# The first bias of 64 experts, added on TensorE by a table of blocks by experts

**Trace summary.** The page is one execution under the profiler, slowest core; times in us unless marked ns, Lnnn a source line. Parts: engine busy times, 40 slices in busy tenths (PEclk is TensorE's granted clock), DMA queues, the critical chain, the costliest instruction groups (busy, mean ns, idle before and its releaser), DMA issues. The chain is left out here.

```text
span 1066.4 us, 16485 instructions
## 1 busy us (share of the span) xinstructions
PE 725.2 (68%) x4499; PEld 546.4 (51%) x4502; DVE 639.2 (60%) x1760; ACT 313.0 (29%) x600; POOL 311.6 (29%) x290
## 2 busy tenths in 40 slices
PE   0556478898969889788984588534399979993000
PEld 0443256476556565565762166221398969893000
DVE  4345988787867887687879777856721111115111
ACT  0222044263343352442630244112133323331000
POOL 0045550000000000000000057740277537733774
PEclk9977767997987889879978587855556565656555
DMA  2953400100001000000010000010133334432111
GB/s 55 377 103 69 68 3 1 21 2 21 1 0 20 0 0 20 1 0 0 0 79 0 1 17 24 26 34 0 26 106 106 108 83 105 109 99 79 36 34 38
DMA packets 80753, 49.93 MB, mean 47 GB/s; under 512 B 54592, under 2 KB 73408, under 8 KB 79552
## 3 DMA queue, kind: packets, MB, share of 16 engines
q1 hardware_dynamic: 72512, 40.99, 14.6%
q0 software_dynamic: 8192, 8.40, 2.9%
HBM read 17.87 MB, written 23.10 MB: 38 GB/s over the span
## 5 line engine op out<-in xcount | busy, mean ns | idle before, releaser
L499 POOL DMA_INDIRECT xs_dram<-xn_all,x_rows x128 | 128.4, 1003 | 568.2 <-DVEq L1228 529.8
L721 PEld LDWEIGHTS outp<-xn,ering 128*128 128x128 f32 x1024 | 141.7, 205 | 23.2 <-issue 5.0
L1274 DVE TENSOR_TENSOR ering<-outp,idx_all 128x64 f32<-128x64 f32 x256 | 40.3, 218 | 163.4 <-PE outp L894 163.0
L721 PE MATMUL outp<-xn,ering 128*128 128x65 f32 x1024 | 136.1, 282 | 1.1 <-ACT ering L548 0.6
L894 PE MATMUL outp<-moe_w,ht 128*128 x512 | 114.8, 401 | 16.3 <-DVEq L1264 8.3
L765 PE MATMUL wide<-ffn_wd,ht 128*128 128x512 f32 x256 | 122.2, 629 | 0.0
L894 PEld LDWEIGHTS outp<-moe_w,ht 128*128 128x128 f32 x512 | 106.5, 308 | 24.0 <-issue 23.9
L639 ACT ACTIVATE ht<-wide,moe_b 128x128 f32<-128x128 f32 x256 | 73.0, 368 | 150.0 <-PE wide L688 146.3
L688 PE MATMUL wide<-ering,moe_w 128*128 128x128 f16 x768 | 96.2, 300 | 10.9 <-DVEq L1221 5.1
L535 ACT ACTIVATE xt<-trp 128x512 f16<-128x512 f16 (+1 forms) x56 | 34.2, 656 | 230.0 <-PE trp L677 230.0
L677 PE MATMUL trp<-ident,xs 128*128 128x128 f16 x384 | 37.9, 264 | 93.3 <-DVEq L1021 58.4
(11 more groups left out here) (195 smaller groups left out, 1075.1 us busy)
## 6 DMA issues: line engine op xcount, KB each, us to landing
xs_dram<-xn_all SPq DMA_DIRECT2D x8, 1024.0 KB, 15.3
ys_dram<-ering SPq DMA_DIRECT2D x64, 128.0 KB
idx_all<-idx_dram SPq DMA_DIRECT2D x8, 512.0 KB, 5.2
h_all<-in_L_ffn_W SPq DMA_DIRECT2D x8, 512.0 KB, 7.1
idx_all<-in_L_ffn_b SPq DMA_DIRECT2D x1, 2048.0 KB, 7.0
xs_dram<-xn_all,x_rows POOLq DMA_INDIRECT x128, 2.1
out<-h_all SPq DMA_DIRECT2D x8, 256.0 KB, 2.6
ering<-xs_dram SPq DMA_TRANSPOSE x64
```

What stands on the lines that cost most here:

```text
L499: pool.indirect_dma_start(out=xs_dram[half][:, :], out_offset=bass.IndirectOffsetOnAxis(ap=x_rows[half][:, k, t:t + 1], axis=0), in_=xn_al ...
L721: last = pe.matmul(outp[s][:, n * W65:(n + 1) * W65], ering[:, i % 4, n * P:(n + 1) * P], xn[s][:, m, :], start=(m == 0 and n == 0), stop= ...
```

**Old kernel.**

- time, median of 3: 1067.11 us (1067.05 to 1067.19)
- the profiled execution's own time: 1068.32 us
- its span: 1066.4 us
- TensorE: matmuls, weight loads busy: 68%, 51%
- VectorE, ScalarE, GpSimd busy: 60%, 29%, 29%
- first matmuls of the mixture's groups: 779.7 to 959.0 us
- from 820 to 860 us: TensorE matmuls, weight loads, ScalarE busy: 38.82, 36.89, 14.19 of 40 us
- granted TensorE clock, whole span; 820 to 860 us: 0.729; 0.54

**Computes.**

```python
logits = xf @ Wr + br
topk_logits, topk_idx = jax.lax.top_k(logits, TOP_K)
gates = jax.nn.softmax(topk_logits, axis=1)
combine = jnp.zeros((T, E), xf.dtype).at[jnp.arange(T)[:, None], topk_idx].add(gates)
for e in range(E):
    h = jax.nn.relu(xf @ W1[e] + b1[e])
    y = h @ W2[e] + b2[e]
    out = out + combine[:, e:e + 1] * y
```

**Change tried.** The bias no longer enters with the relu. Setup splits it into bfloat16 parts, two in one tile of 128 partitions (high part in the first 64, next part in the last 64) and the third in another. `route` makes a table of 0 and 1: row e (and e + 64) has a 1 for each block of expert e. For a group, TensorE first multiplies the parts with four columns of that table, each repeated 128 times, into all 512 columns of the PSUM bank, in two matmuls; the twelve matmuls with the first weights then add to that. ScalarE takes one relu of 512 columns with no bias and loads no expert numbers.

```diff
         moe_w1 = sb("moe_w1", [P, PARTS, EX, HID2], BF16)
-        moe_b1 = sb("moe_b1", [HID2, EX])
+        moe_b1s = sb("moe_b1s", [P, HID2], BF16)
+        moe_b1l = sb("moe_b1l", [P, HID2], BF16)
+        block_of = [sb(f"block_of{k}", [P, BLOCKS], BF16) for k in range(HALVES)]
+        expert_p = sb("expert_p", [P, 1])
         moe_w2 = sb("moe_w2", [HID2, EX, D])
...
         ssm_w1f = ering[:, 2, 0:P]
-        moe_b1r = ering[0:EX, 3, 0:HID2]
+        moe_b1f = ering[:, 3, 0:HID2]
         moe_w1f = h_all[:, TH:, :].rearrange("p t d -> p (t d)")[:, 0:STAGE_E * HID2]
...
 
-        N_SETUP_LOADS = 27
+        N_SETUP_LOADS = 28
         TURNED = (3, 2, 2, 2)
...
                 (ssm_bc[:, 0, :], a["L1_attn_Bm"]), (ssm_bc[:, 1, :], a["L1_attn_Cm"]),
-                (moe_wrf[0:D, :], a["L1_ffn_Wr"]), (moe_wrf[D:P, :], a["L1_ffn_Wr"]), (moe_b1r, a["L1_ffn_b1"]), (moe_br[:, :], bcast_rows(a["L1_ffn_br"], P)),
+                (moe_wrf[0:D, :], a["L1_ffn_Wr"]), (moe_wrf[D:P, :], a["L1_ffn_Wr"]), (moe_b1f[0:EX, :], a["L1_ffn_b1"]), (moe_b1f[EX:P, :], a["L1_ffn_b1"]), (moe_br[:, :], bcast_rows(a["L1_ffn_br"], P)),
                 (ffn_wg[:, :, :], a["L0_ffn_Wg"].rearrange("(c p) e -> p c e", p=P)),
...
         def _(act):
-            act.wait_ge(setup_t, 5)
+            act.wait_ge(setup_t, 4)
             act.activation(emb_t[:, :], trp[0][:, 0:P], ACT.Copy).then_inc(setup_c, 1)
             act.activation(tok_wt[:, :], trp[0][:, P:P + D], ACT.Copy).then_inc(setup_c, 1)
             act.activation(ssm_w1f, trp[0][:, 2 * P:3 * P], ACT.Copy).then_inc(setup_c, 1)
-            act.activation(moe_b1[:, :], trp[0][:, 3 * P:3 * P + EX], ACT.Copy).then_inc(setup_c, 1)
             act.wait_ge(w_loaded, 16 * N_SETUP_LOADS)
...
                     u = g.place()
-                    es = experts(act, half, g)
                     act.wait_ge(hb_mm, g + (half * GROUPS + 1))
-                    for j, e in enumerate(es):
-                        last = act.activation(hbt[u][:, j * P:(j + 1) * P], wide[u][:, j * P:(j + 1) * P], ACT.Relu,
-                                              bias=moe_b1[:, bass.ds(e, 1)])
-                    last.then_inc(hb_ready, 1)
+                    act.activation(hbt[u], wide[u][:, :], ACT.Relu).then_inc(hb_ready, 1)
 
...
             pe.transpose(trp[1][:, 0:D], ssm_w2[:, :], ident[0:D, 0:D]).then_inc(setup_t, 1)
-            pe.transpose(trp[0][:, 3 * P:3 * P + EX], moe_b1r, ident[0:EX, 0:EX]).then_inc(setup_t, 1)
             pe.wait_ge(setup_c, 2)
             for k in range(2):
                 pe.matmul(outp[k][:, 0:D], emb_t[k * D:(k + 1) * D, :], tok_wt[k * D:(k + 1) * D, :],
                           start=True, stop=True).then_inc(table_mm, 1)
             pe.wait_ge(table_ready, 1)
-            pe.wait_ge(setup_c, 4)
+            pe.wait_ge(setup_c, 3)
             pe.wait_ge(setup_done, 1)
...
                 pe.wait_ge(eb_ready, half + 1)
-                pe.matmul(outp[0][0:1, 0:BLOCKS], eb[:, :], ident[:, 0:BLOCKS], start=True, stop=True).then_inc(expert_mm, 1)
+                pe.matmul(outp[0][:, 0:BLOCKS], eb[:, :].to_broadcast([P, P]), ident[:, 0:BLOCKS], start=True, stop=True).then_inc(expert_mm, 1)
 
...
                     es = held[u] = experts(pe, half, g)
+                    mine = block_of[half][:, g.at(GROUP)]
+                    pe.matmul(wide[u][:, :], moe_b1s[:, :], mine.unsqueeze(2).to_broadcast([P, GROUP, P]),
+                              start=True, stop=False)
+                    pe.matmul(wide[u][:, :], moe_b1l[0:EX, :], mine[0:EX, :].unsqueeze(2).to_broadcast([EX, GROUP, P]),
+                              start=False, stop=True)
                     pe.wait_ge(xbt_loaded[u], g.landed(half))
                     for j, e in enumerate(es):
-                        last = by_parts(wide[u][:, j * P:(j + 1) * P],
-                                        lambda part: moe_w1[:, part, bass.ds(e, 1), :].rearrange("p a n -> p (a n)"),
-                                        xbt[:, u, j * P:(j + 1) * P])
+                        for part in range(PARTS):
+                            last = pe.matmul(wide[u][:, j * P:(j + 1) * P],
+                                             moe_w1[:, part, bass.ds(e, 1), :].rearrange("p a n -> p (a n)"),
+                                             xbt[:, u, j * P:(j + 1) * P], start=False, stop=(part == PARTS - 1),
+                                             skip_group_check=True)
                     last.then_inc(hb_mm, 1)
...
             step(dve.tensor_reduce(ssm_bn[:, 3:4], ssm_bc[:, 0, :], AX, ALU.add))
-            dve.wait_ge(setup_t, 5)
+            dve.wait_ge(setup_t, 4)
             step(dve.tensor_scalar(ssm_w2bc[:, :], trp[1][:, 0:D], ssm_bn[:, 3:4], None, ALU.mult))
...
 
-            dve.wait_ge(setup_c, 4)
+            dve.wait_ge(setup_c, 3)
             for src, parts in ((ffn_w1f, ffn_w1), (ssm_w1f, ssm_w1t), (moe_wrf, moe_wr)):
                 for part in range(PARTS):
                     step(dve.tensor_copy(parts[:, part, :], src))
                     if part < PARTS - 1:
                         step(dve.tensor_tensor(src, src, parts[:, part, :], ALU.subtract))
+            step(dve.tensor_copy(moe_b1s[:, :], moe_b1f))
+            step(dve.tensor_tensor(moe_b1f, moe_b1f, moe_b1s[:, :], ALU.subtract))
+            step(dve.tensor_copy(moe_b1s[EX:P, :], moe_b1f[EX:P, :]))
+            step(dve.tensor_copy(moe_b1l[:, :], moe_b1f))
+            step(dve.tensor_tensor(moe_b1f, moe_b1f, moe_b1l[:, :], ALU.subtract))
+            step(dve.tensor_copy(moe_b1l[:, :], moe_b1f))
             dve.wait_ge(decay_ready, 1)
             dve.wait_ge(consts, 9)
+            step(dve.tensor_scalar(expert_p[:, :], iota_p[:, :], float(EX), -float(EX), ALU.is_ge, ALU.mult))
+            step(dve.scalar_tensor_tensor(expert_p[:, :], expert_p[:, :], 1.0, iota_p[:, :], ALU.add, ALU.add))
             dve.sem_inc(setup_done, 2)
...
                 step(dve.tensor_scalar(expert[half][:, :], outp[0][0:1, 0:BLOCKS], -1.0, None, ALU.add))
+                step(dve.tensor_scalar(block_of[half][:, :], outp[0][:, 0:BLOCKS], expert_p[:, 0:1], None, ALU.is_equal))
                 dve.sem_inc(expert_ready, 1)
```

**Predicted.** TensorE was taken to bound the last stage. At the high clock half the time, 64 groups lose some 12 us, setup adds 1 to 2 us, saved gaps return some: 1070 us expected, range 1044 to 1106.

**Effect.** Slower: a run takes 5.0% more time than it did.

The changed kernel takes 1119.93 us (median of 4 runs, 1119.71 to 1120.43), the kernel before 1067.08 us: the ratio is 1.0498, 95% interval 1.0478 to 1.0518. The change costs 53 us.

A forecast was written before the change was run, and what follows sets the result against it.

The forecast's parts named there:

- the place: Last stage, 64 groups of four blocks: TensorE sets the order, one group starting 2.99 us after the last; ScalarE mostly waits.
- the relu saves nothing on the path: Last stage: four ScalarE relus of 368 ns, 1.5 us a group, become one, saving nothing on the path setting the end.
- the price at the low level: Last stage on TensorE: two added 512-column matmuls cost 0.86 us a group, 55 us over 64 groups.
- the step on the clock: Last stage: long matmuls could lift TensorE's clock from 0.5 to 0.6; high level half the time loses some 12 us.
- 1 to 2 us of setup: Setup: the change's added preparation costs 1 to 2 us.
- the saved gaps: Last stage on TensorE: saved issue gaps, like one of 0.31 us, give some time back; no total stated.
- what a group costs at the high level: Last stage on TensorE: a high-level group takes near 2 us before, about 2.45 us after the change.
- the other side: Last stage: clock high nearly throughout, a group about 2.45 us, kernel about 1047 us; chance of faster 0.42.

**Why the prediction was wrong, and where it was right.**

**The main cause.** The second bias matmul has 64 rows of weights, and in that form it holds TensorE at the low clock level, 1.2 GHz, for the whole stage, and leaves two weight loads a group unhidden. With that matmul widened to 128 rows by zeros the kernel took 1068.4 us in place of 1119.9, within the uncertainty of the 1067.5 us measured beside it for the kernel before; the granted clock in the stage rose from 0.50 to between 0.93 and 1.00. With the matmul left out it took 1069.7 us. So the change's other matmul, of 128 rows, is nearly free (with neither matmul the kernel took 1065.1 us), and the 64-row one costs about 50 us. By an estimate from the timeline, 0.23 us in each of 64 groups, the unhidden loads are some 15 us of that; the rest goes with the clock.

**Right: the place, and that the relu saves nothing on the path.** The argument was that TensorE sets the order in this stage and that ScalarE waits for it. Without the two matmuls but with the single relu, the table and the setup, the kernel took 1065.1 us (ratio 0.9981, 0.9967 to 0.9994), 2 us less than before, and the stage was 201.9 us long against 202.3. So the whole loss is TensorE's, and the single relu gives the stage nothing back.

**Right in kind, wrong in size: the price at the low level.** The prediction put two matmuls of 512 columns at 0.86 us a group and 55 us in all if the clock stayed low. In the timeline a group without gaps grew by 1.08 us, from 2.99 to 4.07; the term left out is the two loads around the 64-row matmul, some 0.23 us. Against the true mean group before, 202.3 us / 64 = 3.16 us with its gaps, that is 0.9 us or 58 us for 64 groups: the gaps vanished, as the prediction had said some would. The stage measured 54.8 us longer.

**Wrong, and decisive: the step on the clock.** The prediction let long matmuls lift the clock, because the attention stage, which has matmuls of 512 columns, was granted 0.7 to 0.9, and it took half of the mixture's stage at the high level. The likeness missed the rows: in the attention the long matmuls are of 128 rows. In the changed kernel no stretch of the stage rose above 0.50, though TensorE waited in it only once for long, 2.9 us for a transfer. The lift itself is real: the stage's granted clock was 0.55 to 0.60 with no added matmul, 0.76 to 0.84 with one of 128 rows and 0.93 to 1.00 with two. The range ended at 1106 us because a stage wholly at the low level, which the same text had priced at 55 us, was taken to be out of it. The 1070 us in its middle were not added up either: 12 us lost and 1 to 2 us of setup on 1067 make about 1080, and the 10 us that the saved gaps would have to give back have no working. Setup showed no cost: with the two matmuls alone taken out, the kernel was 2 us faster than before.

**Wrong: what a group costs at the high level.** The prediction put a group at the high level near 2.0 us before and at 2.45 us after the change, from dividing 179 us by 64 groups. Those 179 us (779.7 to 959.0 us in the table of the profile before) are the window from 780 to 960 us and not the stage: it holds 448 second-layer matmuls, which are 56 groups, so 3.2 us for each. The stage begins near 766 us, and its second-layer matmuls alone span 202.3 us. The timeline of the kernel before had the right figure, in one of its stretches at the high level (TensorE, 803 to 813 us; L894 is the second layer, L688 the first):

```profile
806.61 1.10 PE L894 MATMUL outp<-moe_w,ht 128*128 x8 [0.73 <-issue]
807.60 1.67 PE L688 MATMUL wide<-ering,moe_w 128*128 128x128 f16 x12
809.86 1.10 PE L894 MATMUL outp<-moe_w,ht 128*128 x8 [0.59 <-issue]
810.97 1.66 PE L688 MATMUL wide<-ering,moe_w 128*128 128x128 f16 x12
812.66 0.68 PE L894 MATMUL outp<-moe_w,ht 128*128 x2
```

The second-layer matmuls are quick, 1.10 us where they take 1.92 at the low level, and the group is not: 3.25 and 2.80 us from one second-layer batch to the next. There are waits put down to issue, and the twelve first-layer matmuls take 1.67 us, more than the 1.49 us at the low level. With both bias matmuls of 128 rows and the clock near 1.00, four groups still took 13.08 us, against 12.83 us for four at the low level before (832.04 to 844.87 us). So the way to 1047 us that the prediction named as the other side was not open: the clock gives back no more than the two matmuls cost, and the rest is lost again to instructions that come late. Two kinds stand in the trace at these places: loads of expert numbers into registers (0.33 us each), which two second-layer batches of four repeat, and a register operation before every first-layer weight load. No run took either out, so their part was not tested.

**What stays open.** Whether the 64-row form holds the clock down by its rows or by the bare loads around it was not separated. 128 columns of it suffice (1101.6 us, clock 0.50 throughout), and a matmul of 96 rows, whose loads are hidden, does not do it (1071.3 us, clock 0.82 to 1.00). Both fit the bare loads as the cause, and neither proves it.

**What to carry to other kernels.**

Among matmuls of 128 rows, fill a matmul of 64 rows up with zeros, and count a shape that is smaller as a possible loss: here half the rows cost 51.5 us more than all of them. Before pricing work on TensorE by its columns, ask which clock level the stretch will be granted, and what the stage's limit is at the other one; here the higher clock met late instructions and gave back what the two added matmuls cost, and nothing more (1068.4 us with both of 128 rows, 1065.1 us with neither). And take the length of a stage from its first and last instruction, not from a window that was chosen earlier.

**What the hardware showed that was not expected.**

- A weight load of 64 rows is not run beside a matmul of 128 rows, nor the other way round, while loads of 128 rows, and of 96, are. In the changed kernel the second load began as the first bias matmul let go (906.10 us, the matmul having started at 905.54), and the first layer's loads only behind the 64-row matmul (906.64 us). With 128 rows the second load started with the first bias matmul (791.53 beside 791.52 us). Over the stage the wait before that load was 31.4 us with 64 rows and 0.0 with 96 or 128. The Trainium skill, "TensorE: Matmul & The Clock Gate", section "Part 3: Packing small matmuls", under "The mechanism", says that a load overlaps running matmuls only when its row group differs, though it also lets a load go ahead of them when it is for the background weight buffer. From the first the trace differs: loads of the same 128 rows are hidden, and it was the change of rows that bared them.
- A matmul of 64 rows took as long as one of 128 (604 and 634 ns) and the kernel with it took 51.5 us longer over 64 groups, through the clock and the loads beside it. The same page, in "Why this matters for your kernels", says that a single matmul of 32 rows takes the same time as one of 128. For the one instruction the trace agrees, with 64 rows; the price here lay in what stood around it.
- A busy TensorE is no sign of a high clock. From 800 to 850 us the changed kernel's matmuls are recorded as busy for all 50 us at 0.50, those of the kernel with both at 128 rows for 43.3 us at 1.00, with gaps.
